# Moving the first norm, q's projection and rotation, and the turned row maxima in a hand-ordered attention and routing kernel

**Profiler page.** How to read it: one execution, slowest core, us unless ns; L and a number is a source line. 1 busy time by engine, 2 the same in 40 slices (tenths; PEclk the granted TensorE clock), 3 DMA queues, 4 the chain that set the end, 5 groups by cost and what they waited for, 6 DMA issues and landing times.

```text
span 486.5 us, 9335 instructions
## 1 busy us (share of the span) xinstructions
PE 409.0 (84%) x2799; PEld 203.8 (42%) x2799; DVE 403.2 (83%) x1630; ACT 306.1 (63%) x599; POOL 245.1 (50%) x425
## 2 busy tenths in 40 slices
PE   5458887988989899898989989899999878999563
PEld 4233343444435445444544544455444433434121
DVE  6978766888798888888888888898897776996997
ACT  1002584878678787867878786788778331533871
POOL 3142773667565747766665676554344200000895
PEclk9955988999999999999999999999999977999998
DMA  8670044126117022511702341170001010100122
GB/s 256 214 183 1 34 132 96 56 77 130 55 46 165 21 84 90 112 54 67 163 6 84 104 94 59 62 164 23 2 0 64 4 44 0 44 23 22 44 65 86
DMA packets 28435, 36.85 MB, mean 76 GB/s; under 512 B 2145, under 2 KB 24225, under 8 KB 26913
## 3 DMA queue, kind: packets, MB, share of 16 engines
q1 hardware_dynamic: 27312, 34.68, 25.6%
q10 hardware_dynamic: 1072, 1.57, 1.1%
HBM read 19.41 MB, written 16.78 MB: 74 GB/s over the span
## 4 chain that ended last, share of the span: by engine, by line
PE 53%; DVE 15%; ACT 9%; POOL 8%; issue 7%; POOLq 3%; DMA 3%; SPq 1%; DVEq 0%; ACTq 0%
PE PVB L495 12%; PE ROWB L470 10%; PE CHB L483 8%; ACT YS L735 7%; PE MB L535 5%; POOL YS L860 4%; PE ROWB L627 3%; PE CHB L627 3%; PE MB L527 3%; POOL XN L832 3%; PE MB L503 3%; DVE YS L1227 2%; DVE CHB L1227 2%; DVE X L1233 2%; PE ROWB L680 2%
## 5 line engine op out<-in xcount | busy, mean ns | idle before, releaser
L937 DVE CUSTOM_DVE_ANT_0 JUNK<-ROWB,TRI 128x384 bf16<-128x384 f32 (+3 forms) x512 | 220.5, 484 | 41.7 <-PE ROWB L470 40.0
L735 ACT ACTIVATE YS<-CHB 128x512 f32<-128x512 f32 x320 | 172.9, 612 | 36.9 <-PE CHB L483 36.2
L860 POOL TENSOR_SCALAR_AFFINE_SELECT YS<-YS 128x256 f32<-128x256 f32 x256 | 102.1, 408 | 117.9 <-ACT YS L735 111.7
L470 PE MATMUL ROWB<-YS 96*128 96x384 bf16 (+3 forms) x512 | 122.3, 312 | 8.2 <-DVE MX L937 2.9
L483 PE MATMUL CHB<-YS 104*128 104x384 bf16 (+3 forms) x512 | 116.3, 303 | 14.7 <-ACT YS L735 13.7
L495 PE MATMUL PVB<-YS,VP 128*32 128x512 f32 (+3 forms) x1024 | 94.1, 442 | 6.8 <-POOL YS L860 6.4
L470 PEld LDWEIGHTS ROWB<-YS 96*128 96x128 bf16 x512 | 43.1, 100 | 83.7 <-DVE MX L937 47.9
L695 ACT ACTIVATE YS<-MB 8x1024 bf16<-8x1024 bf16 x32 | 32.5, 1016 | 63.0 <-PE MB L516 63.0
L483 PEld LDWEIGHTS CHB<-YS 104*128 104x128 bf16 x512 | 44.2, 98 | 46.5 <-ACT YS L735 26.3
L495 PEld LDWEIGHTS PVB<-YS,VP 128*32 128x32 f32 x1024 | 34.3, 109 | 34.5 <-POOL YS L860 22.2
L899 POOL TENSOR_TENSOR SUM<-YS 128x512 f32<-128x512 f32 x10 | 13.0, 1301 | 61.6 <-ACT YS L803 61.6
(11 more groups left out here) (134 smaller groups left out, 514.2 us busy)
## 6 DMA issues: line engine op xcount, KB each, us to landing
YS<-parts_scratch SPq DMA_DIRECT2D x28, 384.0 KB, 7.0
parts_scratch<-PARTS SPq DMA_DIRECT2D x15, 384.0 KB, 2.4
parts_scratch<-PARTS SPq DMA_DIRECT2D x15, 256.0 KB, 2.1
X<-in_x SPq DMA_DIRECT2D x8, 256.0 KB, 5.0
xn_scratch<-XN2S SPq DMA_DIRECT2D x8, 256.0 KB, 2.0
XS<-xn_scratch SPq DMA_DIRECT2D x8, 256.0 KB, 2.7
out<-X SPq DMA_DIRECT2D x8, 256.0 KB, 2.3
parts_scratch<-PARTS SPq DMA_DIRECT2D x15, 128.0 KB, 1.7
```

Source lines behind the costliest of these rows:

```text
L470: last = pe.matmul(ROWP[BANK[u]][:, col:col + keys], QP[par][0:ROWS_K, pair, P * qb:keys], KZ[par][i % 2][0:ROWS_K, pair, 0:keys], start=T ...
L735: act.activation(PT[s % 2][:, c, :], CH[BANK[c]], ACT.Exp).then_inc(exp_done, 1)
L860: pool.affine_select(out=v, in_=v, pattern=[[0, 2], [1, P]], compare_op=ALU.is_ge, fill=0.0, base=0, channel_multiplier=-1).then_inc(causa ...
L937: last = dve.tensor_tensor_reduce(out=JUNK[BANK[u]][:, col:col + n], in0=ROWP[BANK[u]][:, col:col + n], in1=TRI[:, T - n:T], scale=1.0, sc ...
```

**Old kernel.**

| what | value |
|---|---|
| median of three runs | 486.92 us |
| the profiled execution: its own time | 488.2 us |
| the profiled execution: span | 486.5 us |
| granted PE clock, mean over the span | 0.947 of full speed |
| busy: PE, DVE, ACT, POOL | 84%, 83%, 63%, 50% |
| slots: from `v` 0 to `v` 0 in batch 2 to 3 | 9.69, 11.35, 10.23, 10.67 us |
| a batch in the steady part (batches 1 to 5) | 41.9 to 42.2 us |

**Reference program.**

```python
def _L0_attn_ref(x, W_attn, W_proj):          # x: (8, 512, 128), already normed
    q, k, v = jnp.split(x @ W_attn, 3, axis=-1)     # 16 heads of 8
    q, k = _apply_rope(q, cos, sin), _apply_rope(k, cos, sin)
    att = softmax(where(causal, q @ k.T / sqrt(8), -inf))
    return (att @ v) @ W_proj
...
x = x + _L0_attn_ref(_layernorm(x), L0_attn_W_attn, L0_attn_W_proj)
x = x + _L0_ffn_ref(_layernorm(x), L0_ffn_gate_w, L0_ffn_experts)
```

**Modification.** Four things are moved, and nothing is computed otherwise.

- In `STEP`, `mx` goes from behind `u` 3 to in front of `v` 3: PE turns the row maxima ahead of `v` 3 (128 columns) and of `u` 3, and ACT's copy stands earlier too.
- The transposes of the first norm's tiles for the batch after the next go from slot 2, `x` 4 to slot 2, `x` 1; q's projection from slot 3, `x` 0 to slot 2, `x` 2; the second norm's transposes and the gate logits of the batch before one place later in slot 3. POOL's norm of the four tiles goes from slot 2 (three tiles behind `u` 1, one behind `c` 4) to two tiles behind `c` 7 of slot 0 and two behind `c` 7 of slot 1.
- `rotate` is split: the sine product is a step of its own (`PRODUCT`). For q it stands behind slot 2's `c` 5 and the sum behind slot 2's `c` 7, where both were behind slot 3's `u` 2; for k the product stands behind slot 0's `c` 2 and the sum stays behind `c` 4. The first two cuts and both subtractions of q move from slot 3 and the next slot 0 to slot 3 alone.
- ACT's second norm moves from behind `c` 1 and `c` 6 of slot 2 to behind its `c` 7 and behind slot 3's `v` 1.

```diff
--- before.py
+++ after.py
@@ -44,7 +44,7 @@
 
 
 STEP = [("w", 8), ("n", 0), ("n", 1), ("v", 0), ("u", 0), ("w", 9), ("x", 0), ("u", 1), ("u", 2),
-        ("v", 3), ("u", 3), ("mx", 0), ("v", 1), ("v", 2), ("u", 4), ("c", 0), ("x", 1), ("u", 5),
+        ("mx", 0), ("v", 3), ("u", 3), ("v", 1), ("v", 2), ("u", 4), ("c", 0), ("x", 1), ("u", 5),
         ("c", 1), ("u", 6), ("c", 2), ("x", 2), ("u", 7), ("c", 3), ("c", 4), ("c", 5), ("x", 3),
         ("ot", 0), ("c", 6), ("u", 8), ("c", 7), ("u", 9), ("x", 4)]
 LAST_V = [i for kind, i in STEP if kind == "v"][-1]
@@ -53,16 +53,18 @@
 
 
 EXTRAS = {(0, 1): ("k", 1), (1, 1): ("yT", -1), (1, 2): ("proj", -1), (1, 3): ("v", 1),
-          (2, 4): ("xnT", 2), (3, 0): ("q", 2), (3, 1): ("xn2T", -1), (3, 2): ("logits", -1)}
+          (2, 1): ("xnT", 2), (2, 2): ("q", 2), (3, 2): ("xn2T", -1), (3, 3): ("logits", -1)}
 TURN = [i ^ 16 for i in range(32)]
-ROTATE = {(3, "u", 2): (0, 2), (0, "c", 4): (1, 1)}
-CUT = {(3, "c", 1): (0, 0, 2), (0, "x", 0): (0, 1, 1), (0, "c", 1): (0, 2, 1),
+PRODUCT = {(2, "c", 5): (0, 2), (0, "c", 2): (1, 1)}
+ROTATE = {(2, "c", 7): (0, 2), (0, "c", 4): (1, 1)}
+CUT = {(3, "v", 1): (0, 0, 2), (3, "c", 4): (0, 1, 2), (0, "c", 1): (0, 2, 1),
        (1, "x", 0): (1, 0, 1), (1, "v", 1): (1, 1, 1), (1, "c", 1): (1, 2, 1)}
-SUBTRACT = {(3, "c", 5): (0, 0, 2), (0, "u", 2): (0, 1, 1), (1, "u", 2): (1, 0, 1), (1, "u", 3): (1, 1, 1)}
-NORMALIZE = {(2, "u", 1): (0, 3, 2), (2, "c", 4): (3, 4, 2)}
+SUBTRACT = {(3, "c", 1): (0, 0, 2), (3, "c", 5): (0, 1, 2), (1, "u", 2): (1, 0, 1), (1, "u", 3): (1, 1, 1)}
+NORMALIZE = {(0, "c", 7): (0, 2, 2), (1, "c", 7): (2, 4, 2)}
 PART_ORDER = [(0, 0), (0, 1), (0, 2), (1, 0), (1, 1), (1, 2)]
 
 FIRST_EXTRAS = {(0, 1): ("xnT", 1), (0, 2): ("q", 1), (0, 3): ("k", 1), (1, 3): ("v", 1)}
+FIRST_PRODUCT = {(0, "c", 4): (0, 1), (0, "x", 4): (1, 1)}
 FIRST_ROTATE = {(0, "c", 4): (0, 1), (0, "x", 4): (1, 1)}
 FIRST_CUT = {(1, "x", 0): (0, 0, 1), (1, "v", 1): (1, 0, 1), (1, "c", 1): (1, 1, 1), (1, "u", 6): (0, 1, 1),
              (1, "x", 3): (1, 2, 1), (1, "c", 7): (0, 2, 1)}
@@ -71,7 +73,7 @@
 
 STATISTICS2 = (1, "c", 3)
 RSTD2_AT = (2, "x", 0)
-NORMALIZE2 = {(2, "c", 1): (0, 2), (2, "c", 6): (2, 4)}
+NORMALIZE2 = {(2, "c", 7): (0, 2), (3, "v", 1): (2, 4)}
 
 
 def planned(steps, first):
@@ -83,6 +85,7 @@
 
 
 EXTRAS_OF = planned(EXTRAS, FIRST_EXTRAS)
+PRODUCT_OF = planned(PRODUCT, FIRST_PRODUCT)
 ROTATE_OF = planned(ROTATE, FIRST_ROTATE)
 CUT_OF = planned(CUT, FIRST_CUT)
 SUBTRACT_OF = planned(SUBTRACT, FIRST_SUBTRACT)
@@ -834,10 +837,12 @@
                 if hi == TB:
                     last.then_inc(xn_ready, 1)
 
-            def rotate(w, b):
+            def sine_product(w, b):
                 pool.wait_ge(misc_free, BANK_TURN["qk"[w], b] + 1)
                 pool.nop(nofuse=True)
                 pool.tensor_tensor(TS[w][:, :], TS[w][:, :], ROPE[:, 2 * w + 1, :], ALU.mult)
+
+            def rotate(w, b):
                 pool.drain()
                 if not (isinstance(b, int) and b == 0):
                     pool.wait_ge(part[w], 3 * b)
@@ -877,6 +882,8 @@
                             causal(bt.b, s, i - 2 if i >= 4 else i // 2)
                         if kind == "w" and (s > 0 or bt.prev):
                             causal(vb, vs, i - 2)
+                        if (s, kind, i) in PRODUCT_OF[bt.b]:
+                            sine_product(*PRODUCT_OF[bt.b][s, kind, i])
                         if (s, kind, i) in ROTATE_OF[bt.b]:
                             rotate(*ROTATE_OF[bt.b][s, kind, i])
                         if (s, kind, i) in SUBTRACT_OF[bt.b]:
```

**Effect.** Change in run time: -1.2%.

The changed kernel took 480.78 us (median of four runs, 478.83 to 483.24), the kernel before 486.90 in the same comparison: a ratio of 0.9884, with a 95% interval of 0.9837 to 0.993. It is faster by 6.1 us, 1.2%. The profiled execution took 482.58 us with a span of 480.9, against 488.2 and 486.5.

A forecast was written before the change was run, and what follows sets the result against it. PE was taken to lead, with slots lengthened by its waits. Five steady batches at -0.07, batch 0 at -0.7, batch 6 at -1.3 and batch 7 at -0.5 gave -2.85 us: 484.1 from 486.92, range 479.8 to 488.0.

The forecast's parts named there:

- What bounds: Whole kernel: PE leads the order, and slots 0 to 3 are longer by its waits, 0.6, 1.1, 1.5 and 0.6 us.
- the signs named: Expected: `v` 2 waiting 0.6, `ot` 0.8, `mx` for `n` 0 (1.1 us), batch 0's first unit behind the gate about 81.
- Slot 1, +0.3: Steady slot 1: `v` 3's wait of 1.01 goes, but tiles delay `v` 2, POOL's subtraction and ACT's cut; 0.3 us longer.
- Slot 2, +0.2: Steady slot 2: waits of 0.83 and 0.66 go, q's projection (0.86) and `ot`'s wait (0.8) come; 0.2 us longer.
- that term (0.2 and 0.15): Slot 2: DVE's two `n` instructions meet POOL's tile, costing `mx` 0.2 us and `u` 3 0.15.
- Slot 3, -0.57: Steady slot 3: q's projection (0.86) and `mx`'s wait of 0.39 go, against DVE's delay and POOL's sum; 0.57 us shorter.
- The meeting with POOL's sum: Slot 3: POOL's sum for q (1.26) holds `n` 0 until 13.1 us, so `mx` is ready 0.8 late.
- rival 1: Slot 3: both `n` instructions escape POOL's sum for q, slot shorter by 0.75, total 480.3 us; chance 0.22.
- A steady batch, -0.07: Batches 1 to 5, each: slot terms 0, +0.3, +0.2 and -0.57 add up to -0.07 us.
- Batches 6 and 7: Batch 6 -1.3 us (slot 1 -0.8 without tiles, slot 2 -0.5), batch 7 -0.5 (slot 2, second norm moved).
- Batch 0, -0.7: Batch 0: POOL's tiles make the loads 1.05 later, q's projection (1.7) moves in front of the gate; -0.7 us.
- rival 3: Slot 1: POOL's tiles catch DVE's `n` 1, which waits 0.79 a tile; +5 us, total 489.1; chance 0.13.

The follow-up runs named there:

- tiles_mid: Changed kernel with POOL's four first-norm tiles in slot 1, two behind chunk 1 and two behind chunk 5; 475.07 us, ratio 0.975 to the kernel before.
- k_product_late: Changed kernel with k's sine product back behind chunk 4 of slot 0, directly in front of the sum; 488.18 us, ratio 1.002 to the kernel before.
- changed_norm2_old: Changed kernel with ACT's second norm back behind chunks 1 and 6 of slot 2; 479.87 us, ratio 0.9848 to the kernel before.
- sum_late: Changed kernel with POOL's sum for q moved from behind chunk 7 of slot 2 to behind `u` 0 of slot 3; 476.81 us, ratio 0.9797.
- changed_mx_old: Changed kernel with `mx` back behind `u` 3; 489.76 us, ratio 1.0041 to the kernel before.
- mx_alone: Kernel before with only `mx` moved in front of `v` 3; 487.38 us, ratio 1.0002 to the kernel before.
- changed_extras3_old: Changed kernel with the second norm's transposes and the logits back one place earlier in slot 3; 486.71 us, ratio 1.0014 to the kernel before.
- q_part_alone: Changed kernel with `mx`, k's product and ACT's second norm in their old places, leaving q's part and the first norm's; 487.56 us, ratio 1.0009.
- norm2_alone: Kernel before with only ACT's second norm moved, behind chunk 7 of slot 2 and `v` 1 of slot 3; 487.88 us, ratio 1.0027.

**Why the prediction came out as it did.**

**What bounds: right.** PE leads, and the slots are longer by named waits. Of the signs named, the ones in slots 1 and 2 came, `mx` waited in slot 3, and two did not come as said: `n` 0 was not the instruction that POOL held, and the first unit behind the gate in batch 0 came at 81.99, for about 81.

**Slot 1, +0.3: right in kind, +0.07 measured.** `v` 3's wait went, `v` 2 got one of 0.7 (0.6 was said), the cut came on POOL's heels. But POOL ran ahead of my walk. Counted from `w` 8, which opens the slot on PE (at 141.53 before, 140.83 after), its subtraction ended at 5.78 us for the 6.12 walked, and the cut began at 5.81 for 6.17 walked and 5.73 before. `mx`, in its new place, waited 0.37 us in this slot too, for which I had nothing. tiles_mid shows that the tiles cost the slot 0.86, k_product_late that the product's move gives 1.2: two large terms whose difference was forecast.

**Slot 2, +0.2: +0.09.** `ot` waited 0.63 (said 0.8). `n` 1 beside POOL's tile took 0.20, so `mx` was not held: that term (0.2 and 0.15) was wrong.

**Slot 3, -0.57: -0.40.** The meeting with POOL's sum came, but through the other instruction. I had `n` 0 at 12.0 us behind slot 2's head, held by the sum to about 1.1 us. It came at 11.66, took 0.18 and escaped. `n` 1 came 0.03 us after the sum's start and was held for 1.27, and `mx` waited 0.92 for 0.8. So the price was paid by a margin of 0.03 us, with `n` 0 all but at the 11.6 at which rival 1 has both escape: the mechanism was right, that it struck was luck, though the same luck in every batch. changed_norm2_old crosses the margin the other way. Rival 1, to which I gave 0.22, did not come, and sum_late shows that it would have been worth 0.69 a batch (0.75 was said). That the measured time lies near rival 1's 480.3 is a coincidence of its size with the last two batches' gain, not its mechanism. `n` 1 ended 2.82 us behind the slot's head, sooner than walked (3.02, that is 13.45 less 10.43), so the 0.17 that is missing lies behind `mx`. In which term of ACT's chain, the runs don't show; changed_mx_old shows only that a copy later by 0.86 makes the slot longer by all of it.

**A steady batch, -0.07: -0.33.** The terms above and -0.09 in slot 0 from `mx` (mx_alone shows the same 0.09).

**Batches 6 and 7: the mis-sized term.** They gained 3.5 us for 1.8. The second norm's move gave 0.76 in slot 2 of each for 0.5 (changed_norm2_old gives back just that): I had discounted the wait of 0.83 without a row for the discount. Slot 1 of batch 6 gave 0.80, as said, but not by POOL alone: k_product_late loses 0.54 of it again and changed_mx_old 0.25, so a third came from `mx`, for which I had nothing. `mx` also gave 0.17 in each of slots 1 and 2 of batch 7 (mx_alone shows the same). And slot 3 of batch 6 gave 0.52 for which I had nothing. Beside the late norm it takes both moves, `mx` and the later transposes and logits: changed_mx_old and changed_extras3_old each lose most of it (0.49 and 0.43). With the norm in its old place `mx` is not needed: q_part_alone, which leaves it where it was, has 9.08 for 9.51. I had walked the steady slots and carried single terms over to the last two batches.

**Batch 0, -0.7: +0.32 in the profile.** Slot 1 was costed at +1.05 and took 2.71 more, slot 3 was costed at -1.7 and took 3.06 less, slot 2 was costed at nothing and took 0.67 more. But batch 0 itself is not steady from one execution to the next. Slot 1 of batch 0 in the changed kernel and in sum_late, which issue the same instructions there:

```profile
52.65:69.43 16.78, 13.43 (x77) 6.32 (x76) 9.13 (x40) 9.76 (x21) 13.02 (x18) 0.69 0.22 79
```

```profile
52.25:65.64 13.39, 9.06 (x78) 4.22 (x77) 8.29 (x38) 8.60 (x19) 12.46 (x17) 1.00 0.28 99
```

In the one the granted clock was 0.69 in the mean, in the other 1.00, and 3.4 us lie between them. So the profiles of before (0.88 in that slot) and after can't be compared there. Two others can: norm2_alone has batch 0 as it was before the change (batch 0 has no second norm to do), k_product_late has it as after, and both ran it at a granted clock of 1.00 throughout:

| batch 0, clock 1.00 | slot 1 | slot 2 | slot 3 | sum |
|---|---|---|---|---|
| as before (norm2_alone) | 12.25 | 9.74 | 12.14 | 34.13 |
| as after (k_product_late) | 13.39 | 11.10 | 10.13 | 34.62 |
| forecast | +1.05 | 0 | -1.7 | -0.7 |

So slot 1 is 1.14 longer and slot 3 2.01 shorter, near the two terms as costed. The term that is missing is slot 2, 1.36 longer: q's projection, a wait of 0.63 at `ot` behind it and one of 0.62 at `v` 2 now lie there, and I had nothing for it in batch 0. At a granted clock of 1.00 the change then costs batch 0 about 0.5 us instead of giving 0.7. That rests on one execution of each kernel, so it is likely and not shown. The sum of the other parts (-5.3 us from batch 1 to the end) does not depend on it.

**In all:** the sign and most mechanisms were right, the size was half: -2.85 us said, 6.1 measured. From batch 1 on I had said -2.15 and the profiles show -5.3. About half of this miss is in batches 6 and 7 (1.7 us), 1.3 in the steady ones: 5 x 0.23 in slots 1, 5 x 0.11 in slots 2 and 5 x 0.09 in slots 0, less 5 x 0.17 in slots 3. Part of it is one kind of error: where a wait was to vanish, I took a part of it off again as a precaution. The other part is `mx`, to whose move I gave no gain anywhere.

**What to carry to other kernels.**

The worth of a move in a hand-ordered schedule depends on what stands around it. `mx` in front cost 0.33 us a batch on the kernel before, where it ran into q's projection, and taking it out of the changed kernel cost 1.03. The second norm's move was a loss in both for a steady batch (0.52 alone, and undoing it in the changed kernel won 0.81), though it gave 0.76 in each of the last two. Splitting off k's product was worth 1.20 in the whole, more than the whole gain of 0.33. So judge a part by taking it out of the whole as well as by adding it to the old kernel, and run every part: a sum that seems to turn from loss to gain may only lack one. Follow the newly moved work in the profile to whom it now stands in front of, and look where its engine idles instead: the tiles and the sum, each moved by a few places into idle time, gave more (9.4 us) than the whole change (6.1 us). And a tiny DVE instruction that meets a long POOL instruction, as `n` 1 (0.18 us alone, 1.27 beside the sum), belongs on the list of things that a POOL move can delay.

**What the runs showed of the hardware that was not expected.**

Whether a POOL instruction holds DVE's `n` 1 depends on the instruction. Beside POOL's sum (two SBUF inputs, 1.26 us) `n` 1 took 1.27 and ended with it. Beside a tile of the first norm (one SBUF tensor and two scalars for each partition, 0.79 us) it took 0.20 to 0.40 in eleven places, not to the tile's end. DVE and POOL of the changed kernel in slot 2:

```profile
153.93 0.20 DVE L958 SCALAR_TENSOR_TENSOR NMX<-MX,NMX 128x16 bf16<-128x16 f32 x1
...
153.85 1.57 POOL L835 TENSOR_SCALAR XN<-X,MV,RSTD 128x128 f32<-128x128 f32 x2
```

The Trainium skill ("SBUF — State Buffer", "SBUF: two separate sides") lets any GpSimd instruction that reads SBUF hold the pair against a DVE instruction with two SBUF inputs, such as `n` 1, for its whole length. The sums agree; the tiles do not, and where they differ the measurement decides. Why they don't was not tried. In all eleven places `n` 1 began 0.07 to 0.09 us into the tile, so no run shows a meeting later in one. It also takes the ground from rival 3: in slot 1 its condition came true (`n` 1 at 143.24, 0.07 after POOL's first tile began), and instead of the 0.79 or more that it charges, `n` 1 took 0.40. No semaphore ties `n` 1 to POOL, so this is a place where two engines meet without one.

The second thing is the clock in batch 0. Five kernels issue the same instructions in its slot 1: the changed kernel and changed_extras3_old had a mean granted clock of 0.69 there (16.78 and 16.66 us), changed_norm2_old 0.89 (15.01 us), sum_late and k_product_late 1.00 (13.39 us both), after an idle time of PE at `v` 2 of 2.66, 2.85, 3.08, 2.65 and 2.65 us. In the same slot the clock thus differed between executions, and nothing in the order of the kernel tells them apart.
